# A fifth tap of a depthwise convolution moved off TensorE, half of it through an accumulating DMA

## The chip, the cores and the metric

The program runs on all 8 cores of one Trainium2 chip. Each core works on one image of the batch of 8; the cores exchange nothing. The metric is the device time in microseconds (us) of the slowest core.

## What is computed

The input x is float32, 8 x 224 x 224 x 96 (batch, rows, columns, channels). Four layers follow each other, each of this form:

```
y = relu(x)
y = depthwise_3x3(y, dw_kernel) + dw_bias          # every channel by its own 9 taps, zero padding
y = y @ pw_kernel + pw_bias                        # 1x1 convolution, 96 x 96 channels
inv = gamma * rsqrt(moving_var + 0.001)
y = y * inv + (beta - moving_mean * inv)           # norm with given statistics
```

Everything is float32, and the output has the shape of the input.

## The kernel before

**Layout.** The 96 channels are 3 groups of 32, the 224 rows are 4 bands of 56. A partition holds one channel of one band, so that 4 x 32 = 128 partitions are one *slot*, and three slots (g = 0, 1, 2) hold the whole image in the tile `img`, which stays in SBUF through all four layers. A layer is worked off in 7 strips of 8 rows (in each band), so there are 28 tasks t, and each has three depthwise units (t, g) and three pointwise outputs (t, o). A task that starts a layer is special: `starts_layer(t)`. There are 4 of these and 24 others.

**One depthwise unit** is shared by three engines. ScalarE begins a partial sum `zv` (L421 to L453) with one tap and the bias: one instruction for the even rows of the strip and one for the odd ones, 128 x 896 elements each. VectorE adds further taps (`add_tap`, L554 to L568), one instruction for each tap and row parity, multiply and add in one. TensorE does the rest of the taps in pairs of rows as matmuls with a diagonal weight (`depthwise`, L337 to L366): 8 matmuls for each "window" k, each recorded twice, so 16 records of L352. It then adds `zv` into the same PSUM tile by a product with the identity (L360 to L365, 32 records). ScalarE copies PSUM to `z` (`copy_z`, L455).

In the 24 ordinary tasks, slot 0 has 5 windows on TensorE and 6 VectorE instructions; slots 1 and 2 have 4 windows and 8 VectorE instructions, because `extra_tap` (L168) takes one more tap from TensorE there. That is 22 VectorE instructions in a task. In a starting task TensorE has 6 windows and VectorE 4 instructions in each unit (one more for a halo row after layer 0).

**Pointwise.** `pointwise` (L373) multiplies the three `z` units by the weights `pw_bn`, into which the norm's scale has been multiplied at the start of the program: TensorE spreads the scale over the partitions (L331 to L335), VectorE copies it (`keep_scale`, L532) and multiplies the weights of each layer by it (`scale_weights`, L537). ScalarE writes the output with bias and relu back into `img` (`write_out`, L464).

**Order.** `phases` (L186) gives TensorE's order: in an ordinary task depthwise (t, 0), then the three pointwise outputs of task t - 1, then depthwise (t, 1) and (t, 2). Two PSUM tiles alternate, so a phase waits until ScalarE has emptied the one of two phases before (L319). ScalarE's order follows the same phases (L485 to L505): after the copy of (t, g) for g > 0 it begins `zv` of (t + 1, g); `zv` of slot 0 is begun after the last `write_out` of the task (L505). There are three `zv` buffers (one for each slot) and four `z` buffers. VectorE goes through the units in order; consecutive instructions alternate between even and odd rows, so that none depends on the one right before it. GpSimd makes the diagonal weights at the start of each layer (L290) and sets borders to zero. SyncE's queue loads the input strips in layer 0 as `dw_done` frees their place (L234), copies halo rows between partitions at each change of layer, and stores the output strips in layer 3 (L268).

## Time and profile before

| | |
|---|---|
| median of 3 runs | 709.74 us (706.92 to 714.32) |
| the profiled execution | 706.18 us |
| its span on the slowest core (core 4) | 704.4 us |
| spans of the other cores | 679.9 to 682.2 us, and 703.8 us on core 5 |
| layers, by VectorE's work on core 4 | 14 to 178 us, 189 to 350 us, 358 to 524 us, 532 to 687 us |

The rows of this profile come from core 4, whose granted TensorE clock was 1.00 in some stretches and 0.81 in others; the other stretches can be read as those of a core that has the full clock throughout. The engines are PE (TensorE), PEld (its weight load), DVE (VectorE), ACT (ScalarE), POOL (GpSimd) and SP (SyncE). Instructions on one engine overlap a little in the records: one begins before the one ahead of it has ended, so the spacing of starts is the cost of one more instruction, not the recorded duration.

### The profile page before, as it was taken

What the parts mean: (1) busy time and instruction counts of PE and PEld (TensorE: products, weight loads), DVE (VectorE), ACT (ScalarE), POOL (GpSimd) and SP (SyncE); (2) the same over time, 40 slices, a digit from 0 to 9 for tenths busy, and PEclk for the clock granted to TensorE, in tenths of its full rate; (3) what the DMA queues carried; (4) which work ended last, traced back from release to release, by engine and by line L of the source; (5) the groups of instructions that cost most, each with busy time, mean ns of one, the idle gap of its engine ahead of it and who ended that gap; (6) DMA issues with size and microseconds to landing.
All of it is one profiled execution on the core that took longest, in us unless ns stands there. A gap on an engine that the chain in (4) does not pass through costs nothing.

```text
span 704.4 us, 29887 instructions; the slowest of 8 cores (679.9 to 704.4 us)
## 1 busy us (share of the span) xinstructions
PE 659.9 (94%) x14210; PEld 276.1 (39%) x14210; DVE 628.7 (89%) x617; ACT 488.3 (69%) x362; POOL 54.8 (8%) x23
## 2 busy tenths in 40 slices
PE   3898799999999999988999999999999999988995
PEld 1443344334334434443433443343444444443342
DVE  4899999999299899999859899999977999999991
ACT  4987777885575677767485657666759778666843
POOL 1000000006200000000900000000080000000000
PEclk9999988888888899999888888888999999999999
DMA  8734323300000000000000000000000134412444
GB/s 252 256 108 160 106 81 135 122 2 3 3 17 2 17 3 3 4 3 2 3 18 2 17 3 3 2 3 3 3 3 18 41 123 160 160 79 84 160 160 158
DMA packets 8968, 43.66 MB, mean 62 GB/s; under 512 B 1104, under 2 KB 3472, under 8 KB 8464
## 3 DMA queue, kind: packets, MB, share of 16 engines
q1 hardware_dynamic: 8704, 41.54, 16.5%
q8 instruction: 111, 1.82, 1.0%
q10 hardware_dynamic: 144, 0.23, 0.2%
q14 instruction: 9, 0.07, 0.0%
HBM read 20.86 MB, written 19.35 MB: 57 GB/s over the span
## 4 chain that ended last, share of the span: by engine, by line
PE 50%; DVE 43%; issue 3%; DMA 3%; ACT 0%; SPq 0%; ACTq 0%; DVEq 0%
DVE zv L566 42%; PE ps L352 23%; PE ps L382 12%; PE ps L389 8%; PE ps L363 7%; DMA img<-x_dram 3%; DVE img L549 0%; ACT zv L422 0%; DVE pw_bn L542 0%; SPq L232 0%; DVE img L616 0%; SPq L233 0%; DVEq L562 0%; ACTq L437 0%; ACT img L476 0%
## 5 line engine op out<-in xcount | busy, mean ns | idle before, releaser
L566 DVE SCALAR_TENSOR_TENSOR zv<-img,small,zv 128x896 f32<-128x896 f32 (+1 forms) x576 | 611.3, 1137 | 46.6 <-ACT zv L422 46.6
L352 PE MATMUL ps<-img,diag 32*64 32x448 f32 x6144 | 340.6, 582 | 12.3 <-POOL diag L292 12.3
L461 ACT ACTIVATE z<-ps 128x1792 f32<-128x1792 f32 x84 | 140.5, 1672 | 125.3 <-PE ps L363 125.3
L352 PEld LDWEIGHTS ps<-img,diag 32*64 32x64 f32 x6144 | 140.6, 140 | 204.1 <-issue 182.9
L476 ACT ACTIVATE img<-ps,bias 128x1792 f32<-128x1792 f32 x84 | 146.8, 1747 | 73.6 <-PE ps L382 45.4
L422 ACT ACTIVATE zv<-img,small 128x896 f32<-128x896 f32 (+1 forms) x168 | 179.7, 1116 | 0.3
L382 PE MATMUL ps<-z,pw_bn 32*64 32x448 f32 x2688 | 148.1, 584 | 0.0
L363 PE MATMUL ps<-zv,small 32*32 32x448 f32 x2688 | 97.3, 587 | 24.3 <-DVE zv L566 24.3
L389 PE MATMUL ps<-z,pw_bn 32*32 32x448 f32 x2688 | 96.9, 583 | 0.0
L382 PEld LDWEIGHTS ps<-z,pw_bn 32*64 32x64 f32 x2688 | 59.7, 140 | 87.1 <-issue 85.9
L292 POOL TENSOR_TENSOR diag<-small 128x384 f32<-128x384 f32 x12 | 52.0, 4350 | 344.3 <-PE ps L363 336.0
L389 PEld LDWEIGHTS ps<-z,pw_bn 32*32 32x32 f32 x2688 | 52.0, 105 | 37.3 <-issue 21.1
L363 PEld LDWEIGHTS ps<-zv,small 32*32 32x32 f32 x2688 | 23.6, 105 | 90.5 <-DVE zv L566 52.3
L418 ACT ACTIVATE img<-img 128x1800 f32<-128x1800 f32 (+1 forms) x15 | 26.7, 1777 | 1.3 <-DMA img<-x_dram 1.3
L616 DVE TENSOR_SCALAR img<-ps,bias 128x896 f32<-128x896 f32 x1 | 1.2, 1152 | 9.2 <-PE ps L382 9.2
L518 DVE TENSOR_SCALAR z<-small 128x24 f32<-128x24 f32 x1 | 0.2, 179 | 9.8 <-DMA small<-small_dram 9.8
L549 DVE TENSOR_SCALAR img<-img 128x1800 f32<-128x1800 f32 x6 | 6.6, 1092 | 1.7 <-DMA img<-x_dram 1.7
L566 DVE SCALAR_TENSOR_TENSOR zv<-halo,small,zv 128x224 f32<-128x224 f32 x18 | 8.0, 445 | 0.0
L301 POOL MEMSET halo<- 128x678 f32 x1 | 0.7, 666 | 69.5 <-DVE pw_bn L542 69.5
L408 ACT ACTIVATE z<-z 128x24 f32<-128x24 f32 x1 | 0.2, 222 | 7.6 <-DVE z L518 7.6
L309 POOL MEMSET halo<- 64x226 f32 x2 | 0.6, 281 | 58.2 <-PE ps L363 58.2
L422 ACT ACTIVATE zv<-halo,small 128x224 f32<-128x224 f32 x9 | 5.1, 561 | 0.0
(22 smaller groups left out, 10.3 us busy)
## 6 DMA issues: line engine op xcount, KB each, us to landing
out_dram<-img SPq DMA_DIRECT2D x20, 900.0 KB, 5.4
img<-x_dram SPq DMA_DIRECT2D x18, 900.0 KB, 6.0
img<-x_dram SPq DMA_DIRECT2D x3, 1125.0 KB, 11.9
out_dram<-img SPq DMA_DIRECT2D x2, 450.0 KB, 5.9
pw_bn<-pw_dram SPq DMA_DIRECT2D x1, 576.0 KB, 16.7
halo<-img SPq DMA_DIRECT2D x9, 56.0 KB, 2.6
img<-img SPq DMA_DIRECT2D x9, 56.0 KB, 2.2
halo<-img SPq DMA_DIRECT2D x3, 84.0 KB, 2.1
```

The lines of the kernel that those rows point to most:

```text
L292: nc.gpsimd.tensor_tensor(diag[:, g, :, :], ident.unsqueeze(1).broadcast_to([PARTITIONS, own, GROUP]), small[:, n:n + own].unsqueeze(2).br ...
L352: nc.tensor.matmul(ps[m % 2][pair * 2 * GROUP:(pair + 1) * 2 * GROUP, b, 0:BLK], diag[part, g, 2 * k:2 * k + 2, :].rearrange("p k o -> p ( ...
L363: last = nc.tensor.matmul(ps[m % 2][s * GROUP:(s + 1) * GROUP, b, 0:BLK], ident[part, :], zv[part, q % ZV_SLOTS, s:s + SUBS + 1:SUBS, :], ...
L382: last = nc.tensor.matmul(ps[m % 2][pair * 2 * GROUP:(pair + 1) * 2 * GROUP, s, 0:BLK], pw_bn[part, layer(t), g, 0:2 * GROUP], z_of(t, g, ...
L389: last = nc.tensor.matmul(ps[m % 2][b * GROUP:(b + 1) * GROUP, s, 0:BLK], pw_bn[part, layer(t), g, 2 * GROUP:C], z_of(t, g, b, part), **flags)
L418: nc.scalar.activation(flat_rows(g, slot, rows), flat_rows(g, slot, rows), ACT.Relu).then_inc(relu_by_scalar, 1)
L422: nc.scalar.activation(to, source, ACT.Identity, bias=columns(DW_BIAS, PAIRS + layer(t) * GROUPS + g, 1), scale=tap_weight(layer(t), g, pa ...
L461: nc.scalar.activation(z[:, q % Z_SLOTS, :, :], ps[m % 2][:, :, 0:BLK], ACT.Copy).then_inc(z_ready, 1)
L476: nc.scalar.activation(rows[:, first:first + ROWS, 1:1 + W].rearrange("p (r s) w -> p r s w", s=SUBS)[:, :, 0:subs, :], ps[m % 2][:, 0:sub ...
L549: nc.vector.tensor_scalar(flat_rows(0, slot, rows), flat_rows(0, slot, rows), 0.0, None, ALU.max).then_inc(relu_by_vector, 1)
L566: nc.vector.scalar_tensor_tensor(out=to, in0=source, scalar=tap_weight(l, g, parity, k), in1=to, op0=ALU.mult, op1=ALU.add).then_inc(zv_re ...
L616: nc.vector.tensor_scalar(rows.rearrange("p (r s) w -> p r s w", s=SUBS)[:, :, SUBS // 2:SUBS, :], ps[m % 2][:, SUBS // 2:SUBS, 0:BLK].rea ...
```

## The change

1. The fifth tap (step k = 4) leaves TensorE in slot 0 as well: `extra_tap` holds for all three slots in the 24 ordinary tasks. TensorE does 4 windows in every one of these units.
2. In all 72 of these units the even-row half of that fifth tap leaves VectorE too. ScalarE scales the input rows by the tap's weight into a buffer (`scale_tap`, one 128 x 896 instruction), and GpSimd's queue issues a DMA with an adding destination (`accum_op`) that adds this buffer to the even-row half of `zv`, SBUF to SBUF, 128 rows of 3,584 bytes (448 KB). It waits for `zv_begun` and `tap_scaled`. The buffer for slots 0 and 2 is the new tile `scaled`; for slot 1 it is half of the `z` buffer that depthwise unit (t, 0) fills later.
3. `zv` is laid out by parity, so that each half is one contiguous run for the DMA.
4. VectorE's order in a unit becomes: odd, odd, wait for the DMA, even, odd, even, odd, even. It has 7 instructions in each unit, 21 in an ordinary task.
5. ScalarE scales the tap of (t + 1, g) ahead of the copy of (t, g) for g > 0; slot 0's is scaled right ahead of `begin_zv(t + 2, 0)`. `scale_tap` waits for the DMA that last read the same buffer, and `copy_z` of slot 0 waits for the DMA of slot 1.
6. The norm's scale is applied in `write_out` as the per-partition scale of the same instruction. The spreading of the scale over the partitions, its copy, and the four multiplications of the weights are gone. The weights are loaded for two layers at the start and for one more at each change of layer.

```diff
+EXTRA_SLOTS = (0, 1, 2)
+DMA_SLOTS = (0, 1, 2)
+IN_Z = 1
...
-        zv = sb("zv", [PARTITIONS, ZV_SLOTS, ROWS, W])
+        zv = sb("zv", [PARTITIONS, ZV_SLOTS, 2, ROWS // 2, W])
+        scaled = sb("scaled", [PARTITIONS, ROWS // 2, W])
...
-        pw_bn = sb("pw_bn", [PARTITIONS, LAYERS, GROUPS, C])
+        pw = sb("pw", [PARTITIONS, 2, GROUPS, C])
         bias = sb("bias", [PARTITIONS, PAIRS])
-        scale = sb("scale", [PARTITIONS, WIDE])
-
-        work = z[:, 3, 0, 0:8 * WIDE].rearrange("p (n k) -> p n k", n=8)
-        spread = z[:, 3, 1, 0:PAIRS * GROUP].rearrange("p (k o) -> p k o", k=PAIRS)
-        ones = z[:, 3, 2, 0:PARTITIONS]
-        scale_rows = halo[:, :, :].rearrange("p g w -> p (g w)")[:, 0:LAYERS * C]
+        scale = sb("scale", [PARTITIONS, PAIRS])
...
-            return g > 0 and not starts_layer(t)
-
-        def last_step(t, g):
-
-            return 4 if extra_tap(t, g) else 3
+            return g in EXTRA_SLOTS and not starts_layer(t)
+
+        def dma_tap(t, g):
+
+            return g in DMA_SLOTS and t < TASKS and not starts_layer(t)
+
+        def dma_taps_before(t, g):
+            return sum(dma_tap(q // GROUPS, q % GROUPS) for q in range(GROUPS * t + g))
+
+        def added(g):
+            return tap_added[1 if g == IN_Z else 0]
+
+        def sharers_before(t, g):
+            return sum(dma_tap(q // GROUPS, q % GROUPS) and (q % GROUPS == IN_Z) == (g == IN_Z)
+                       for q in range(GROUPS * t + g))
+
+        def vector_steps(t, g, parity):
+
+            extra = extra_tap(t, g) and not (parity == 0 and dma_tap(t, g))
+            return list(range(first_step(t), 5 if extra else 4))
+
+        def scaled_tap(t, g):
+
+            if g == IN_Z:
+                return z[:, (GROUPS * t) % Z_SLOTS, 0:2, :].rearrange("p b (i w) -> p (b i) w", w=W)
+            return scaled[:, :, :]
...
-            sp.dma_start(pw_bn[:, :, :, :], pw_in).then_inc(pw_loaded, 16)
+            sp.dma_start(pw[:, :, :, :], pw_in[:, 0:2, :, :]).then_inc(pw_loaded, 16)
...
+                if l < LAST:
+                    sp.dma_start(pw[:, (l + 1) % 2, :, :], pw_in[:, l + 1, :, :]).then_inc(pw_loaded, 16)
...
-            pool.wait_ge(weights_ready, LAYERS)
-            nc.gpsimd.memset(halo[:, :, :], 0.0).then_inc(halo_ready, 1)
+            nc.gpsimd.memset(halo[:, :, :], 0.0).then_inc(borders_ready, 1)
+
+            def add_scaled_taps(t):
+
+                for g in range(GROUPS):
+                    if dma_tap(t, g):
+                        pool.wait_ge(zv_begun, pieces_before(GROUPS * t + g) + 1)
+                        pool.wait_ge(tap_scaled, dma_taps_before(t, g) + 1)
+                        pool.dma_start(zv[:, (GROUPS * t + g) % ZV_SLOTS, 0, :, :].rearrange("p r w -> p (r w)"),
+                                       scaled_tap(t, g).rearrange("p r w -> p (r w)"),
+                                       accum_op=ALU.add).then_inc(added(g), 16)
+
+            for t in range(1, STRIPS):
+                add_scaled_taps(t)
...
+                for t in range(STRIPS * l + 1, STRIPS * (l + 1)):
+                    add_scaled_taps(t)
...
-            def spread_scale():
-
-                pe.wait_ge(ones_ready, 1)
-                pe.wait_ge(spread_ready, 1)
-                nc.tensor.matmul(ps[1][:, 0, 0:PAIRS * GROUP], ones[0:GROUP, :],
-                                 spread[0:GROUP, :, :].rearrange("p k o -> p (k o)"), start=True, stop=True
-                                 ).then_inc(scale_spread, 1)
...
-                                                zv[part, q % ZV_SLOTS, s:s + SUBS + 1:SUBS, :],
+                                                zv[part, q % ZV_SLOTS, s % 2, s // 2:s // 2 + 3:2, :],
...
-                if m == 1:
-                    pe.wait_ge(rows_kept, 1)
                 if kind == "pw" and starts_layer(t):
-                    pe.wait_ge(weights_ready, layer(t) + 1)
+                    pe.wait_ge(pw_loaded, 16 * max(1, layer(t)))
...
+                if g == 0 and IN_Z is not None and dma_tap(t, IN_Z):
+                    act.wait_ge(added(IN_Z), 16 * (sharers_before(t, IN_Z) + 1))
                 nc.scalar.activation(z[:, q % Z_SLOTS, :, :], ps[m % 2][:, :, 0:BLK], ACT.Copy
                                      ).then_inc(z_ready, 1)
+
+            def scale_tap(t, g):
+
+                if not dma_tap(t, g):
+                    return
+                l, n, count = layer(t), strip(t), sharers_before(t, g)
+                input_ready(act, t, g)
+                if count > 0:
+                    act.wait_ge(added(g), 16 * count)
+                if g == IN_Z and t > 1:
+                    act.wait_ge(pw_done, GROUPS * (t - 1))
+                nc.scalar.activation(scaled_tap(t, g),
+                                     image(slice(0, PARTITIONS), g, slot_in(l, ROWS * n), ROWS // 2, 2, ROW_DX[4]),
+                                     ACT.Copy, scale=tap_weight(l, g, 0, 4)).then_inc(tap_scaled, 1)
...
-                    bias=bias[:, l * GROUPS + o:l * GROUPS + o + 1]).then_inc(out_written, 1)
+                    bias=bias[:, l * GROUPS + o:l * GROUPS + o + 1],
+                    scale=scale[:, l * GROUPS + o:l * GROUPS + o + 1]).then_inc(out_written, 1)
 
             for g in range(GROUPS):
                 relu_input(0, g)
                 begin_zv(0, g)
             for m, (kind, t, g) in enumerate(PHASES):
                 if kind == "dw":
+                    if g > 0 and not ends_layer(t):
+                        scale_tap(t + 1, g)
                     copy_z(m, t, g)
                     if layer(t) == 0 and g + 1 < GROUPS:
                         relu_input(strip(t) + 1, g + 1)
+                    if g == 0 and starts_layer(t):
+                        scale_tap(t + 1, 0)
                     if not ends_layer(t) and (g > 0 or starts_layer(t)):
                         begin_zv(t + 1, g)
                 else:
@@ -502,6 +543,7 @@
                         else:
                             begin_zv(t + 1, 2)
                     elif g == out_order(t)[-1] and not ends_layer(t + 1):
+                        scale_tap(t + 2, 0)
                         begin_zv(t + 2, 0)
...
-            nc.vector.tensor_tensor(spread[:, :, :], ident.unsqueeze(1).broadcast_to([PARTITIONS, PAIRS, GROUP]),
-                                    scale[:, 0:PAIRS].unsqueeze(2).broadcast_to([PARTITIONS, PAIRS, GROUP]),
-                                    ALU.mult).then_inc(spread_ready, 1)
             link(nc.vector.tensor_tensor(work[:, 2, :], columns(PW_BIAS), columns(MEAN), ALU.subtract))
             link(nc.vector.tensor_tensor(work[:, 3, :], work[:, 2, :], scale[:, :], ALU.mult))
-            nc.vector.tensor_tensor(bias[:, :], work[:, 3, PAIRS:WIDE], columns(BETA, PAIRS, PAIRS), ALU.add).then_inc(bias_ready, 1)
-            def keep_scale():
-
-                dve.wait_ge(scale_spread, 1)
-                nc.vector.tensor_copy(scale_rows, ps[1][:, 0, 0:LAYERS * C]).then_inc(rows_kept, 1)
-
-            def scale_weights(l):
-                if l == 0:
-                    dve.wait_ge(rows_kept, 1)
-                    dve.wait_ge(pw_loaded, 16)
-                row = scale_rows[:, l * C:(l + 1) * C].unsqueeze(1).broadcast_to([PARTITIONS, GROUPS, C])
-                nc.vector.tensor_tensor(pw_bn[:, l, :, :], pw_bn[:, l, :, :], row, ALU.mult).then_inc(weights_ready, 1)
...
+            def begun_at(t, g, parity, part):
+
+                before = pieces_before(GROUPS * t + g)
+                if parity == 0:
+                    return before + (2 if part else 1)
+                return before + pieces(t) - (0 if part or halo_parity(t) != 1 else 1)
...
+                if dma_tap(t, g):
+                    piece(1, steps[1][0])
+                    piece(1, steps[1][1])
+                    dve.wait_ge(added(g), 16 * (sharers_before(t, g) + 1))
+                    for later, k in zip(steps[1][2:] + [None], steps[0]):
+                        piece(0, k)
+                        if later is not None:
+                            piece(1, later)
+                else:
+                    for k in steps[1]:
+                        piece(0, k)
+                        piece(1, k)
 
             dve.wait_ge(borders_ready, 1)
             for t in range(TASKS):
                 for g in range(GROUPS):
                     sum_taps(t, g)
-                    if t == 0 and g == 0:
-                        keep_scale()
-                    if g == 0 and layer(t) == 0:
+                    if layer(t) == 0 and g == (1 if t == 0 else 0):
                         relu_input(strip(t) + 1)
-                    if t == 0 and g == GROUPS - 1:
-                        scale_weights(0)
-                    if t == 2:
-                        scale_weights(g + 1)
```

## Rows read from the trace of the kernel before

**Rows 1.** Span and granted clock of two cores; columns are span, mean TensorE clock.
```profile
core 0: 681.5 us, clock 0.990
core 4: 704.4 us, clock 0.911
```

**Rows 2.** Page, part 1: busy time, share of the span, instructions.
```profile
PE 659.9 (94%) x14210; PEld 276.1 (39%) x14210; DVE 628.7 (89%) x617; ACT 488.3 (69%) x362; POOL 54.8 (8%) x23
```

**Rows 3.** Page, part 2: granted clock in tenths, 40 slices of 17.6 us.
```profile
PEclk9999988888888899999888888888999999999999
```

**Rows 4.** Two stretches of core 4: length, busy per engine, clock, DMA share, GB/s.
```profile
426.00:451.00 25.00, 25.00 (x500) 9.92 (x496) 23.39 (x23) 16.43 (x13) 0.00 (x0) 0.81 0.01 3
600.00:625.00 25.00, 22.26 (x545) 10.12 (x561) 25.00 (x25) 16.45 (x13) 0.00 (x0) 1.00 0.29 113
```

**Rows 5.** Chain that ended last, core 4: start, length, what.
```profile
432.28 4.79 PE ps L352 x80
...
541.38 120.61 DVE zv L566 x117
```

**Rows 6.** Timeline of VectorE, core 4: start, length, instructions merged.
```profile
12.35 0.18 DVE L523 TENSOR_SCALAR z<-z 128x24 f32<-128x24 f32 x1
12.57 0.30 DVE L524 RECIPROCAL z<-z 128x24 f32<-128x24 f32 x1
...
547.09 140.34 DVE L566 SCALAR_TENSOR_TENSOR zv<-img,small,zv 128x896 f32<-128x896 f32 x132
```

**Rows 7.** Groups by line and shape: busy us, mean ns of one, idle before.
```profile
L566 DVE SCALAR_TENSOR_TENSOR zv<-img,small,zv 128x896 f32<-128x896 f32 x558 | 596.1, 1144 | 35.0 <-ACT zv L422 35.0
L352 PE MATMUL ps<-img,diag 32*64 32x448 f32 x6144 | 340.6, 582 | 12.3 <-POOL diag L292 12.3
```

**Rows 8.** Timelines of ScalarE and TensorE, core 4, at either clock.
```profile
609.19 1.76 ACT L476 ACTIVATE img<-ps,bias 128x1792 f32<-128x1792 f32 x1 [0.50 <-PE ps L382]
610.85 2.15 ACT L422 ACTIVATE zv<-img,small 128x896 f32<-128x896 f32 x2
...
600.35 1.05 PE L363 MATMUL ps<-zv,small 32*32 32x448 f32 x32 [1.34 <-DVE zv L566]
...
424.11 2.15 ACT L422 ACTIVATE zv<-img,small 128x896 f32<-128x896 f32 x2
...
449.19 1.12 ACT L422 ACTIVATE zv<-img,small 128x896 f32<-128x896 f32 x1
...
427.14 3.94 PE L352 MATMUL ps<-img,diag 32*64 32x448 f32 x64
...
432.21 4.86 PE L352 MATMUL ps<-img,diag 32*64 32x448 f32 x80
437.00 1.26 PE L363 MATMUL ps<-zv,small 32*32 32x448 f32 x32
```

**Rows 9.** DMA issues: count, KB each, median us from issue to landing.
```profile
out_dram<-img SPq DMA_DIRECT2D x20, 900.0 KB, 5.4
img<-x_dram SPq DMA_DIRECT2D x18, 900.0 KB, 6.0
...
halo<-img SPq DMA_DIRECT2D x9, 56.0 KB, 2.6
```

**Rows 10.** Timeline of GpSimd, core 4.
```profile
9.87 2.41 POOL L292 TENSOR_TENSOR diag<-small 128x384 f32<-128x384 f32 x3 [8.32 <-DMA small<-small_dram]
81.82 0.67 POOL L301 MEMSET halo<- 128x678 f32 x1 [69.53 <-DVE pw_bn L542]
...
334.08 17.09 POOL L292 TENSOR_TENSOR diag<-small 128x384 f32<-128x384 f32 x2 [120.27 <-PE ps L363]
```

**Rows 11.** Timelines of VectorE and ScalarE at the start, core 4.
```profile
21.91 1.10 DVE L549 TENSOR_SCALAR img<-img 128x1800 f32<-128x1800 f32 x1 [1.73 <-DMA img<-x_dram]
22.92 8.59 DVE L566 SCALAR_TENSOR_TENSOR zv<-img,small,zv 128x896 f32<-128x896 f32 x8
...
25.65 1.70 ACT L418 ACTIVATE img<-img 128x1800 f32<-128x1800 f32 x1 [1.33 <-DMA img<-x_dram]
```

More of the change, by code:

```diff
@@ L100, in conv_stack @@
         zv_partial = sem("zv_partial")
+        tap_scaled = sem("tap_scaled")
+        tap_added = [sem("tap_added_own"), sem("tap_added_z")]
         zv_ready = sem("zv_ready")
@@ L149, in tap_weight, with columns @@
             return small[:, n:n + 1]
-        def columns(kind, first=0, count=WIDE):
-            return small[:, kind * WIDE + first:kind * WIDE + first + count]
+        def columns(kind, first=0, count=PAIRS):
+            return small[:, kind * PAIRS + first:kind * PAIRS + first + count]
         def halo_parity(t):
@@ L287, in _ @@
         def _(pool):
-            nc.gpsimd.memset(ones[:, :], 1.0).then_inc(ones_ready, 1)
             def diagonals(l, g):
@@ new lines, in piece @@
+                        add_tap(t, g, parity, k, zv[:, slot, parity, :, :],
+                                image(everything, g, slot_in(l, ROWS * n), ROWS // 2, 2, dx))
+                    elif parity == 0 and halo_parity(t) == 0:
+                        add_tap(t, g, 0, k, zv[:, slot, 0, 1:ROWS // 2, :],
+                                image(everything, g, even + 2, ROWS // 2 - 1, 2, dx))
+                        add_tap(t, g, 0, k, zv[:, slot, 0, 0, :], halo[:, g, dx:dx + W])
+                    elif parity == 0:
+                        add_tap(t, g, 0, k, zv[:, slot, 0, :, :], image(everything, g, even, ROWS // 2, 2, dx))
+                    elif halo_parity(t) == 1:
+                        add_tap(t, g, 1, k, zv[:, slot, 1, 0:ROWS // 2 - 1, :],
+                                image(everything, g, odd, ROWS // 2 - 1, 2, dx))
+                        add_tap(t, g, 1, k, zv[:, slot, 1, ROWS // 2 - 1, :], halo[:, g, dx:dx + W])
+                    else:
+                        add_tap(t, g, 1, k, zv[:, slot, 1, :, :], image(everything, g, odd, ROWS // 2, 2, dx))
@@ L617, in _ @@
                                     ps[m % 2][:, SUBS // 2:SUBS, 0:BLK].rearrange("p s (r w) -> p r s w", w=W),
-                                    bias[:, LAST * GROUPS + o:LAST * GROUPS + o + 1], None, ALU.add
+                                    scale[:, LAST * GROUPS + o:LAST * GROUPS + o + 1],
+                                    bias[:, LAST * GROUPS + o:LAST * GROUPS + o + 1], ALU.mult, ALU.add
                                     ).then_inc(tail_written, 1)
```

74 lines of the change are left out of this document (27 added, 47 removed).

## The prediction, made before the changed kernel was run

> **What bounds the kernel now.** I read first the spans and clocks: the cores run the same program, but core 4, with a mean granted clock of 0.91, needs 23 us more than core 0 with 0.99 [rows 1]. So TensorE's clock still matters. The busy shares of core 4, PE 94% and DVE 89% [rows 2], do not say which of the two limits. The stretches do: at the granted clock of 0.81 TensorE is busy 25 of 25 us and VectorE 23.4; at 1.00 VectorE is busy 25 of 25 and TensorE 22.3 [rows 4]. The chain of waits agrees: TensorE's pieces in the first kind of stretch, VectorE's without a break in the other, 120.6 us in one of them [rows 5].
>
> So an ordinary task costs the larger of two sums. **VectorE:** 132 instructions take 140.34 us, 1.063 us each [rows 6]; 22 of them are 23.39 us, and one relu of the input (21.91 to 22.92 [rows 11]) comes on top in layer 0, 24.4. **TensorE at 0.81:** from one begin of slot 0 to the next, 424.11 to 449.19, 25.08 us [rows 8]. By the clock in 40 slices (8 is 0.81) [rows 3], held against the layers' times in the table, core 4's 24 ordinary tasks divide like this: in layer 0 about three at full clock and three at 0.81, in layers 1 and 2 seven at 0.81 and five at full clock, in layer 3 six at full clock.
>
> **The change, part by part.**
> *TensorE* loses one window in slot 0, 16 records. The x80 group takes 4.86 us and the x64 group 3.94 [rows 8], so 0.92 us: 25.08 becomes 24.16. At full clock it is no limit (24 x 16 records x 340.6/6144 = 21 us in all, beside VectorE) [rows 7].
> *VectorE* has 21 instructions for 22: 22.32 us. Its second instruction in each of the 72 units now depends on the first. Between linked small instructions the trace shows a start 0.04 us after the end of the one before (12.35 + 0.18 to 12.57) [rows 6]; 1.144 + 0.04 instead of 1.063 is 0.12 us, 0.37 for a task. New floor: 22.7 us, in layer 0 23.7.
> *ScalarE* gets 3 more instructions of the 128 x 896 kind, 1.13 us each, 1.03 as spacing (2.15 for two) [rows 8]. It is busy 16.4 of 25 us [rows 4], so 19.5 afterwards; in layer 0, with two relus of 1.70 [rows 11], near 22.9 of 23.7. That is covered, barely in layer 0; without the cover its excess would be paid one for one. Applying the norm's scale in the write costs nothing: the first tap has a scale and a bias from a column too and takes 1.13 us for 896 elements, where the write takes 1.76 for 1792 [rows 8].
> *The start:* VectorE waited 1.73 us for the second strip before it could go on at 22.92 [rows 11]. It now does unit (0, 1) first, and the copy (0.6) and four weight products (0.4 each) are gone, 4 to 5 us together. But slot 1's relu ends at 27.35, and after it stand a new scaling (1.03) and the two begins (2.15) for unit (1, 0), so that VectorE starts that unit at 30.5 and not at 31.9: I count 1.5 us. Lower bound 0, upper bound 5.
> *Halo and queues:* GpSimd's zeroing of the halo moves ahead of its wait; nothing waits for it until layer 1. SyncE's queue gets a weight load at each change of layer, behind the halo copies, needed a layer later. The diagonals of the next layer stand behind the layer's last accumulating DMA, which VectorE needs earlier anyway. Nothing for each.
>
> **The DMA is the open term.** Call D the time from the end of the even-row begin to VectorE's release. Slot 0 is the tight one, because its scaling, its begin, the DMA, the sum, the product with the identity and three pointwise outputs follow each other in one ring:
> scaling 1.04, even begin 1.12, D, then even, odd, even, odd, even (4 x 1.063 + 1.15 = 5.40), 0.05 to TensorE, and from the identity product to the next free ScalarE 10.50 at full clock (600.35 to 610.85), 12.19 at 0.81 (437.00 to 449.19) [rows 8].
> The ring takes 18.1 + D or 19.8 + D. It is hidden while D is below 4.6 us (22.7 - 18.1) or 4.4 (24.16 - 19.8). Slots 1 and 2 have two and three times that slack: their begins come one and two units of VectorE before use. The wait of `copy_z` of slot 0 for slot 1's DMA comes two VectorE units after slot 1's last sum, 15.1 us; less the identity product (1.05), the copy (1.7), two scalings (2.1), the even begin (1.1) and some 2 us by which the sums run ahead, it costs nothing while D is below 7.
>
> No row has an accumulating DMA or one that GpSimd issued. A 56 KB copy within SBUF lands in 2.6 us and a 900 KB store in 5.4, a load in 6.0 [rows 9]. Between the first two a plain copy of 448 KB takes 3.9. An adding copy reads its destination besides, so it moves up to twice the bytes, which is the 900 KB row, 5.4. Bounds 2.6 and 7 (a load of 6.0 plus a microsecond for the other queue); I take the middle of 3.9 and 5.4, 4.6. In layer 3 the DMA engines are 0.3 busy with image strips [rows 4], and layer 0's strips are as large [rows 9]; a DMA that meets a running transfer shares with it: I add 0.3 of its data part of 2.2, so D is 5.3.
>
> The Trainium skill, page "DMA: Bandwidth & Descriptors", section "Anatomy of one DMA — SWDGE (gpsimd) path", gives 2.0 us plus the bytes over 436 GB/s, an estimate of 3.1 us for 448 KB and of 4.1 with the destination read as well; by it the DMA would be hidden in the middle layers, and the result would be the second case below. No row of this trace shows it.
>
> **The sum on core 4:** layer 0, full clock: 3 x (24.4 - 23.7) = -2.1; at 0.81 the ring has 19.8 + 5.3 = 25.1, as before, 0. Layers 1 and 2: 5 x (23.39 - 22.7) = -3.5 and 7 x (25.08 - 24.4) = -4.8. Layer 3: 18.1 + 5.3 = 23.4, as before, 0. Start -1.5. Together -11.9 us of 704.4, 1.7%. The execution profiled took 706.18, half a per cent below the median of 709.74; 1.7% off the median is **698 us**.
>
> **The rivals.**
> *The DMA is short (D under 4, also beside other traffic).* Then VectorE's and TensorE's floors hold everywhere: 3 x 0.7 + 3 x 0.92 + 5 x 0.7 + 7 x 0.92 + 6 x 0.7 + 1.5 = 20 us, 689 us. For it: the 2.6 us row and its 0.01 DMA share in the middle layers. Against: it must read, add and write back.
> *The DMA is long, and slower is the result.* One mechanism: the ring of slot 0. It decides from D = 5.3 in the full-clock tasks (18.1 + D over 23.39) and 5.3 at 0.81 (over 25.08), 6.3 in layer 0's full-clock tasks. With D = 6 in all layers: -0.9 + 2.2 in layer 0, 12 x 0.7 = 8.5 in the middle, 6 x 0.7 = 4.2 in layer 3, -1.5: +12.5 us, **722 us**; with D = 7 some 24 more, 747. For it: 900 KB loads take 6.0 us, and in layers 0 and 3 a strip's transfer starts at the very event (the end of a depthwise phase, or of a write) that precedes the DMA. Against: D is hidden on two of three slots.
> *It lands in between, D about 5 to 5.6,* and what TensorE and VectorE save is eaten by the ring: within 1%, about 706.
> *GpSimd cannot issue while VectorE runs.* The trace shows this for its products: two diagonals take 17.09 us where three took 2.41 with VectorE idle, and they end at 351.2, 1.5 us after VectorE's work of layer 1 (the table); but a memset beside busy VectorE takes 0.67 us [rows 10], so what is kept out is reading, not writing. If making the DMA's descriptors were kept out as well, the DMA would start only once VectorE idles at its wait: 4.6 us of stall in each of 72 units, 330 us less some 20, about 1,020 us. The Trainium skill, page "SBUF — State Buffer", section "Who interferes with whom", has a VectorE instruction with two SBUF inputs keep out only GpSimd's reads, and one in a two-port mode all of GpSimd, the making of descriptors too. By that rule only layer 0's relu (1.10 us for 1800 elements, faster per element than the taps [rows 11]) could hold a DMA up, an estimate of 6.6 us at most for the six of them; no row shows that yet.
>
> **How the numbers follow.** Chances: the forecast (D 4 to 5) 0.31; short DMA 0.24; in between 0.19; long DMA 0.21; issue kept out 0.05. What a measurement here can tell from no change is about 1%. Faster by over 1%: the short case and nearly all of the forecast, 0.53. Within 1%: the middle case and the forecast's edge, 0.21. Slower: 0.26. The range reaches down to the short DMA with the upper bound at the start (3.5 us more: 686), and a little lower because the length of the stretches at 0.81 can differ (each task there costs about 1.7 us more than one at full clock), 682; upwards to D a little over 6, 726. Outside it lies most of the long tail, some 0.15.
>
> **What would show it right or wrong.** In the new trace: 21 VectorE instructions in 22.7 us wherever it does not wait; x64 groups of L352 in every ordinary unit; VectorE's idle time before its third instruction of slot 0 put down to the DMA (none or little in the middle layers, some in layers 0 and 3), and none in slots 1 and 2; landing near 4.6 us. The diagonal rows of GpSimd should stay as they are. It would be wrong if D is off by more than 0.7 us, if VectorE waits in slots 1 or 2, or if ScalarE is busy without a break in layer 0 and `copy_z` comes late there.

## The result, and the profile after

The changed kernel takes 740.08 us (median of 4 runs, 739.67 to 742.47), the kernel before in all its runs 712.03. The ratio is 1.038, 95% interval 1.031 to 1.046: **slower**, where the prediction had 698 us and a range that ended at 726. (The comparison leaves out runs in which a die was held back, one of the kernel before's among them.) The profiled execution has a span of 738.0 us on core 0, against 704.4 of before [rows 1, 2].

In the changed kernel's lines L376 is the windows with a diagonal weight, L385 the product with the identity, L411 and L404 the pointwise outputs, L602 VectorE's sum, L496 the scaling, L442 the begin, L483 the copy to `z` and L512 the write.

From the page of the changed kernel; parts 1, 2, 5 and 6, read as in the rows of before:

```profile
PE 624.4 (85%) x13824; PEld 266.4 (36%) x13824; DVE 611.8 (83%) x587; ACT 558.8 (76%) x434; POOL 75.9 (10%) x94
...
PEclk9988989889999999999899999999899989998999
...
L602 DVE SCALAR_TENSOR_TENSOR zv<-img,small,zv 128x896 f32<-128x896 f32 (+1 forms) x552 | 596.5, 1143 | 99.7 <-DMA zv<-scaled 59.0
...
L512 ACT ACTIVATE img<-ps,bias,scale 128x1792 f32<-128x1792 f32 x84 | 154.4, 1838 | 75.4 <-PE ps L411 46.3
...
L411 PE MATMUL ps<-z,pw 32*32 32x448 f32 x2688 | 115.8, 698 | 0.0
...
zv<-scaled POOLq DMA_DIRECT2D x48, 448.0 KB, 4.5
...
img<-x_dram SPq DMA_DIRECT2D x18, 900.0 KB, 7.4
```

Both engines that bounded the kernel have less to do, PE 624 us for 660 and DVE 612 for 629 [rows 2], and both are idle more. VectorE is idle 99.7 us before its sums, 59 of them put down to the DMA from `scaled`; by its timeline these waits are slot 0's. The median landing is 4.5 us, as forecast (4.6). L411, slot 1's pointwise output, has become slower per matmul, 698 ns for 583, though nothing in it was changed.

Where the time went follows from the end of VectorE's last sum in each layer, before and after: layer 0 178.3 and 205.2, layer 1 349.7 and 373.4, layer 2 523.8 and 545.0, layer 3 687.4 and 719.9. So layer 0 lost 26.9 us, layers 1 and 2 gained 3.2 and 2.5, layer 3 lost 11.3, and 1.1 were lost behind it; together 33.6. The prediction had -3.6, -8.3, 0 and 0.

The gain of layers 1 and 2 cannot be put down to the change. The figures of before are those of core 4, which ran part of these layers at 0.81; core 0 of the changed kernel has no such stretch. Core 0 of the kernel before, with a mean clock of 0.99 [rows 1], ended its layers at 178.1, 340.2, 502.4 and 664.5 us. Held against it, the same core lost 27, 6, 9 and 13 us in the four layers, and 56.5 us in its whole span (681.5 to 738.0). Cores differ in layer 0: core 3 of the changed kernel ended it at 196.9 us, core 0 at 205.2.

**The ring in a middle layer.** The chain of waits of the changed kernel, core 0, layer 1 (start, length, what):

```profile
296.62 1.03 ACT scaled L496
297.65 1.04 ACT zv L442
298.69 0.28 issue
298.97 4.18 DMA zv<-scaled
303.15 0.02 issue
303.18 5.41 DVE zv L602 x5
...
308.64 1.43 PE ps L385 x32
310.07 4.10 PE ps L411 x95
314.17 4.78 PE ps L404 x96
...
320.72 1.03 ACT scaled L496
```

This is the ring that the prediction wrote down, closed on itself: 24.10 us. From the end of the begin to VectorE's release it is 0.28 + 4.18 + 0.03 = 4.49 us, so the term D = 4.6 was right. But from the identity product to the next scaling it is 12.08 (308.64 to 320.72), not 10.50. The windows of the same core say why (length, busy of each engine, clock, DMA share, GB/s):

```profile
308.00:310.00 2.00, 1.36 (x40) 0.64 (x48) 1.96 (x3) 0.79 (x1) 0.86 (x1) 0.79 0.17 32
310.00:312.00 2.00, 2.00 (x55) 1.20 (x63) 2.00 (x3) 1.67 (x1) 0.00 (x0) 0.50 1.05 197
312.00:314.00 2.00, 2.00 (x64) 0.73 (x33) 2.00 (x3) 0.00 (x0) 0.00 (x0) 0.86 0.04 8
314.00:316.00 2.00, 2.00 (x51) 0.95 (x48) 2.00 (x3) 1.79 (x1) 0.00 (x0) 1.00 0.00 0
```

TensorE had waited 2.43 us for slot 0's sum, and then runs at a granted clock of 0.50, which is 1.2 GHz, for some 3 us, just where the ring passes through it. In the kernel before this wait was 1.34 us and the product that followed took 1.05 [rows 8].

Core 3 of the same execution has the ring with and without the fall, TensorE's timeline in layer 1:

```profile
251.50 1.05 PE L385 MATMUL ps<-zv,small 32*32 32x448 f32 x32 [2.57 <-DVE zv L602]
252.28 3.26 PE L411 MATMUL ps<-z,pw 32*32 32x448 f32 x96
...
274.19 1.81 PE L385 MATMUL ps<-zv,small 32*32 32x448 f32 x32 [2.51 <-DVE zv L602]
275.68 4.07 PE L411 MATMUL ps<-z,pw 32*32 32x448 f32 x96
...
298.38 1.81 PE L385 MATMUL ps<-zv,small 32*32 32x448 f32 x32 [2.49 <-DVE zv L602]
```

Up to 274 us its clock is 1.00, and from one identity product to the next the ring takes 22.69 us (251.50 to 274.19), the predicted floor. Then the clock falls to 0.50, and the next ring takes 24.19 us (274.19 to 298.38). The waits are nearly the same, 2.57 and 2.51 us: a wait of this length is followed by the lower clock in most tasks, not in all.

**The ring in layer 0.** The same chain there, and the timeline of SyncE's queue beside it:

```profile
88.36 10.97 DMA zv<-scaled
99.34 0.03 issue
99.36 3.35 DVE zv L602 x4
...
104.82 1.81 PE ps L385 x32
```

```profile
88.42 0.33 SPq L256 DMA_DIRECT2D img<-x_dram  x1
...
92.64 0.33 SPq L256 DMA_DIRECT2D img<-x_dram  x1
```

The adding DMA goes at 88.36 and lands after 10.97 us. Two input strips of 900 KB each start 0.06 and 4.3 us after it. Five of VectorE's six waits of this kind in the layer are 5.1 to 8.2 us each, the last is 1.6. TensorE waits 9 us behind the one shown, and its clock falls here as well. ScalarE is held too: slot 2's scaling uses the same buffer and waits 4.2 us for this DMA, 16 us in the layer. What a buffer of its own would give back was not tried.

### The profile page after: what moved, and what is told of

It reads as the page before. It is cut to its first block, busy times and chain, and to the rows that moved or that the text cites. A ratio compares the mean times of both kernels' runs of the same rounds, so it can differ in the third digit from the quotient of the medians.

```text
span 738.0 us, 29401 instructions; the slowest of 8 cores (719.8 to 738.0 us)
## 1 busy us (share of the span) xinstructions
PE 624.4 (85%) x13824; PEld 266.4 (36%) x13824; DVE 611.8 (83%) x587; ACT 558.8 (76%) x434; POOL 75.9 (10%) x94
## 4 chain that ended last, share of the span: by engine, by line
PE 41%; DMA 21%; DVE 17%; ACT 11%; issue 8%; SPq 0%; ACTq 0%
DMA zv<-scaled 19%; PE ps L404 17%; DVE zv L602 17%; PE ps L411 14%; PE ps L385 6%; ACT zv L442 5%; PE ps L376 3%; ACT scaled L496 3%; DMA img<-x_dram 3%; ACT img L512 1%; ACT z L483 1%; SPq L249 0%; DVE img L660 0%; SPq L250 0%; ACT z L496 0%
## 5 line engine op out<-in xcount | busy, mean ns | idle before, releaser
L602 DVE SCALAR_TENSOR_TENSOR zv<-img,small,zv 128x896 f32<-128x896 f32 (+1 forms) x552 | 596.5, 1143 | 99.7 <-DMA zv<-scaled 59.0
L376 PE MATMUL ps<-img,diag 32*64 32x448 f32 x5760 | 295.2, 541 | 11.4 <-ACT img L438 11.4
L512 ACT ACTIVATE img<-ps,bias,scale 128x1792 f32<-128x1792 f32 x84 | 154.4, 1838 | 75.4 <-PE ps L411 46.3
L483 ACT ACTIVATE z<-ps 128x1792 f32<-128x1792 f32 x84 | 138.8, 1652 | 70.9 <-PE ps L385 70.9
L376 PEld LDWEIGHTS ps<-img,diag 32*64 32x64 f32 x5760 | 123.9, 130 | 174.3 <-issue 136.8
L385 PE MATMUL ps<-zv,small 32*32 32x448 f32 x2688 | 102.7, 623 | 95.4 <-DVE zv L602 95.4
L442 ACT ACTIVATE zv<-img,small 128x896 f32<-128x896 f32 (+1 forms) x168 | 179.6, 1116 | 0.3
L404 PE MATMUL ps<-z,pw 32*64 32x448 f32 x2688 | 134.5, 539 | 0.0
L411 PE MATMUL ps<-z,pw 32*32 32x448 f32 x2688 | 115.8, 698 | 0.0
L326 POOL DMA_DIRECT2D zv<-scaled x48 | 41.4, 863 | 472.2 <-ACT zv L442 472.2
L404 PEld LDWEIGHTS ps<-z,pw 32*64 32x64 f32 x2688 | 56.8, 131 | 76.8 <-issue 76.2
L411 PEld LDWEIGHTS ps<-z,pw 32*32 32x32 f32 x2688 | 62.4, 119 | 56.6 <-issue 41.5
L385 PEld LDWEIGHTS ps<-zv,small 32*32 32x32 f32 x2688 | 23.3, 108 | 156.4 <-DVE zv L602 117.5
L496 ACT ACTIVATE scaled<-img,small 128x896 f32<-128x896 f32 x48 | 49.8, 1037 | 18.5 <-DMA zv<-scaled 18.5
L496 ACT ACTIVATE z<-img,small 128x896 f32<-128x896 f32 x24 | 24.8, 1032 | 0.0
L310 POOL TENSOR_TENSOR diag<-small 128x384 f32<-128x384 f32 x12 | 11.2, 941 | 57.6 <-PE ps L385 50.0
L602 DVE SCALAR_TENSOR_TENSOR zv<-halo,small,zv 128x224 f32<-128x224 f32 x18 | 8.0, 447 | 0.0
```

Of the source, the lines that this page charges most:

```text
L310: nc.gpsimd.tensor_tensor(diag[:, g, :, :], ident.unsqueeze(1).broadcast_to([PARTITIONS, own, GROUP]), small[:, n:n + own].unsqueeze(2).br ...
L326: pool.dma_start(zv[:, (GROUPS * t + g) % ZV_SLOTS, 0, :, :].rearrange("p r w -> p (r w)"), scaled_tap(t, g).rearrange("p r w -> p (r w)") ...
L376: nc.tensor.matmul(ps[m % 2][pair * 2 * GROUP:(pair + 1) * 2 * GROUP, b, 0:BLK], diag[part, g, 2 * k:2 * k + 2, :].rearrange("p k o -> p ( ...
L385: last = nc.tensor.matmul(ps[m % 2][s * GROUP:(s + 1) * GROUP, b, 0:BLK], ident[part, :], zv[part, q % ZV_SLOTS, s % 2, s // 2:s // 2 + 3: ...
L404: last = nc.tensor.matmul(ps[m % 2][pair * 2 * GROUP:(pair + 1) * 2 * GROUP, s, 0:BLK], pw[part, layer(t) % 2, g, 0:2 * GROUP], z_of(t, g, ...
L411: last = nc.tensor.matmul(ps[m % 2][b * GROUP:(b + 1) * GROUP, s, 0:BLK], pw[part, layer(t) % 2, g, 2 * GROUP:C], z_of(t, g, b, part), **f ...
```

## The experiments

Three theories. **Theory 1:** the loss runs through slot 0's ring alone; the DMAs of slots 1 and 2 are hidden. **Theory 2:** layer 0's part of it comes from the adding DMA meeting the input loads. **Theory 3:** TensorE's wait for slot 0's sum costs its clock, and so lengthens the ring. The rivals: ScalarE's added work or the write with a scale costs, adding DMAs cost in any slot, or the ring is long for another reason. The first four kernels ran on one chip, the next four on a second, the last four on a third; the kernel before took 694.2, 694.5 and 694.2 us there. The changed kernel was timed again on the third chip alone, so that differences to its 733.6 us are across chips for the first eight.

**Slots 1 and 2 only.**

```diff
-EXTRA_SLOTS = (0, 1, 2)
-DMA_SLOTS = (0, 1, 2)
+EXTRA_SLOTS = (1, 2)
+DMA_SLOTS = (1, 2)
```

> Slot 0 as in the kernel before (5 windows on TensorE, 6 VectorE instructions, no DMA); slots 1 and 2 keep the scaled tap and the adding DMA. Theory 1 (the loss comes from slot 0's ring: scaling, begin, DMA, sum, identity product, three pointwise outputs, write): without it an ordinary task is VectorE's 20 instructions, 20 x 1.063 + 2 x 0.12 = 21.5 us at full clock (20.9 on TensorE), 25.1 where the clock is 0.81. With the division of before, 14 tasks gain 1.8 us: about 685 us, 0.96 of before. VectorE shows no wait for a DMA. Rival (any adding DMA costs: slots 1 and 2 wait for theirs too, or copy_z of slot 0 waits for slot 1's, above all in layer 0): VectorE or ScalarE wait for the DMA in slots 1 and 2, 705 us or more.

Measured: 688.6 us, median of 8 (674.5 to 742.7), before 694.2. Repeated on the third chip:

> The kernel with DMAs in slots 1 and 2 only, unedited, beside the changed kernel on one chip, since its times varied with the clock before (674 to 700 us). It is now bound by TensorE: 20.9 us a task at full clock, 25.1 at 0.81. Faster than before by 1 to 3%, the slowest core set by the stretches at 0.81; faster than the changed kernel by 6 to 8%. If slots 1 and 2 had a hidden cost it would be no faster than the kernel before.

Measured: 688.6 us, median of 4 (685.0 to 693.7), before 694.2: 0.8% faster, just short of the 1 to 3% expected, and 6% faster than the changed kernel there. The page of the first run has TensorE as the bound, 95% busy, and its cores' spans spread from 643 to 673 us with clocks from 0.995 down to 0.944. VectorE waits 4.5 us for slot 1's DMA in the first ordinary task of layer 0 and 2.4 to 2.7 us in each later one (25.0 us a task), and up to 1.9 elsewhere. Theory 1 holds in the main; the rival is right in layer 0.

**Slot 0's tap on VectorE.**

```diff
-DMA_SLOTS = (0, 1, 2)
+DMA_SLOTS = (1, 2)
```

> All three slots keep the fifth tap off TensorE, but slot 0's even-row half is done by VectorE and not by a DMA: 8 + 7 + 7 = 22 VectorE instructions, as many as before, and TensorE's window stays removed. Theory 1 (slot 0's ring): the ring is gone, a task takes VectorE's 23.6 us at full clock, 24.2 where the clock is 0.81; layer 0 about 24.6; total 700 to 708 us, no slower than before. Rival (the loss comes from ScalarE's added work and the write with a scale, not from the ring): stays above 725 us.

Measured: 701.4 us (700.7 to 702.7), before 694.2. The only difference to the changed kernel is who adds slot 0's even-row half, and it is worth about 32 us against the changed kernel's 733.6 on the third chip. VectorE no longer waits within the ordinary tasks of layers 1 to 3, where its timeline has

```profile
203.70 143.02 DVE L602 SCALAR_TENSOR_TENSOR zv<-img,small,zv 128x896 f32<-128x896 f32 x132
```

which is 22 instructions in 23.8 us, 0.4 more than in the 140.34 us for the same number before [rows 6], of which the two dependent starts explain 0.27; in layer 0 some waits of up to 3.3 us remain. So the write's scale and ScalarE's added work are not the loss. It is 1.0% slower than before.

**Loads held back.**

```diff
                         sp.wait_ge(dw_done, GROUPS * (n - 2) + g + 1)
+                        if g > 0 and dma_tap(n - 1, 0):
+                            sp.wait_ge(added(0), 16 * (sharers_before(n - 1, 0) + 1))
```

> The changed kernel, but in layer 0 SyncE's queue starts the input strips of slots 1 and 2 only after slot 0's adding DMA has landed. Theory 2 (layer 0 loses 27 us since two 900 KB loads begin at the moment of that DMA and share the 16 engines with it, 11 us to land instead of 4.5): landing falls to 4.5 us, a task of layer 0 from 30.8 to about 24.5 us, total about 715 us. Rival (ScalarE, which has two relus more in layer 0, is late there, and the DMA's long landing is only part of it): layer 0 stays over 28 us a task, total 730 or more.

Measured: 734.9 us (732.2 to 757.5). This was a miss: two waits of one task on VectorE's timeline show it.

```profile
63.03 5.40 DVE L604 SCALAR_TENSOR_TENSOR zv<-img,small,zv 128x896 f32<-128x896 f32 x5 [1.48 <-DMA zv<-scaled]
...
76.53 12.97 DVE L604 SCALAR_TENSOR_TENSOR zv<-img,small,zv 128x896 f32<-128x896 f32 x12 [4.84 <-DMA zv<-z]
```

Slot 0's wait falls from 8.2 us to 1.5 in this task, so the loads were its cause there; but the held loads now meet slot 1's DMA, whose median landing in the layer rises from 7.9 to 9.1 us, and VectorE waits 4.8 us there. The layer keeps about 30 us a task in its first half. In layer 0 the transfers have to go somewhere; moving them moves the wait.

**TensorE kept busy.**

```diff
-                first = 0 if starts_layer(t) else 2 if extra_tap(t, g) else 1
+                first = 0 if starts_layer(t) or g == 0 else 2 if extra_tap(t, g) else 1
```

> The changed kernel, but TensorE does two windows more in slot 0 of ordinary tasks (6 instead of 4), taps that are added elsewhere already, so the output counts them twice; VectorE, ScalarE and the DMAs are unchanged. Theory 3 (TensorE waits 2.4 us for slot 0's sum, and its granted clock then falls to 0.5 for about 3 us just in the ring's identity product and first pointwise output, 1.5 us on the ring): with 1.6 us of matmuls in the wait it shrinks under 1 us, the clock stays at 1.00, the ring falls from 24.1 to about 22.7 us; in layers 1 to 3 some 18 x 1.3 us less, about 716 us, faster with more work. Rival (the ring is long for another reason, the clock does not matter): same as the changed kernel, 740 us, or slower.

Measured: 733.4 us (731.1 to 733.9), no clear gain in the total, since the slowest core, 4, ran at 0.90. But another core answers the question. On core 6, whose clock was 0.97 on average, VectorE's and TensorE's timelines in layer 1, and a window:

```profile
221.82 113.54 DVE L602 SCALAR_TENSOR_TENSOR zv<-img,small,zv 128x896 f32<-128x896 f32 x105 [1.04 <-DMA zv<-scaled]
```

```profile
272.66 1.05 PE L385 MATMUL ps<-zv,small 32*32 32x448 f32 x32 [1.00 <-DVE zv L602]
273.44 3.26 PE L411 MATMUL ps<-z,pw 32*32 32x448 f32 x96
...
295.35 1.05 PE L385 MATMUL ps<-zv,small 32*32 32x448 f32 x32 [1.01 <-DVE zv L602]
```

```profile
274.00:276.00 2.00, 2.00 (x85) 1.29 (x64) 2.00 (x3) 1.55 (x1) 0.00 (x0) 1.00 0.89 164
```

With 1.5 us more matmuls TensorE waits 1.0 us, its clock stays at 1.00, L411 takes 3.26 us for 4.52, and the ring closes in 22.69 us (272.66 to 295.35) without a wait of VectorE in five tasks: the predicted floor of 22.7. With core 3 of the changed kernel, where the same ring takes 22.69 or 24.19 us by the clock alone, Theory 3 is shown for the middle layers. The repair does not reach every task: on this core the tasks of layer 2 take 23.0 to 24.4 us and those of layer 3 24.1 to 25.2, though the clock falls to 0.50 only once and twice there. In layer 3 the chain of waits has DMAs that land after 5.2 to 5.4 us, beside the stores, and a pointwise output (L404) of 5.6 us for 4.8 at full clock, which stays unexplained.

**The norm's part alone.**

```diff
-EXTRA_SLOTS = (0, 1, 2)
-DMA_SLOTS = (0, 1, 2)
+EXTRA_SLOTS = (1, 2)
+DMA_SLOTS = ()
```

> The change without any adding DMA: slots 1 and 2 have their fifth tap on VectorE as before, slot 0 keeps its window on TensorE; what is left is the norm's scale in the write, the smaller weight load, the layout of zv by parity and the new order at the start. Prediction's step: the start gains 1.5 us and the scale in the write costs nothing. Since the changed kernel's trace shows the write at 1.84 us instead of 1.76, I now expect 84 x 0.08 = 7 us more ScalarE time, hidden: total 2 us below the kernel before, ratio 0.995 to 1.0. Rival (the later write is on TensorE's path through the PSUM tiles): 1.005 to 1.01.

Measured: 689.6 us (689.2 to 689.9), before 694.5: 4.8 us less, more than expected. VectorE starts the third task's 22 instructions at 59.09, where in the profile of before the step of the same place began at 63.93: the start alone gives it.

**A copy in place of the sum.**

```diff
-                                       accum_op=ALU.add).then_inc(added(g), 16)
+                                       ).then_inc(added(g), 16)
```

> The changed kernel with the DMA copying instead of adding (the same 448 KB, queue and waits; what stood in the even half of zv is overwritten, so one tap and the bias are missing there). Theory (an adding copy reads its destination besides and so moves more): landing falls from 4.4 us to about 3.5 in layers 1 and 2, slot 0's ring by 0.9. Rival (the queue and the writing set the time): landing stays at 4.2 to 4.5. In layer 0, if the adding DMA suffers by the bytes it moves beside the loads, its median of 7.4 falls under 6; if by waiting for the loads, it stays.

Measured: 702.0 us (median of 3, 696.8 to 717.3). Its issues on the page:

```profile
zv<-scaled POOLq DMA_DIRECT2D x48, 448.0 KB, 2.9
```

So the adding is 1.5 us of the 4.4 (0.9 was expected), and the ring in layer 1 falls to VectorE's sum, 137.69 us for 126 instructions or 22.95 a task. In layer 0 slot 0 and 2 land in 3.2 us at the median and slot 1 in 5.8 (5.1 and 7.9 adding), and the waits for slot 0 fall to 3.4 to 5.1 us: both the bytes and the loads count there.

**Layer 0 as before.**

```diff
-            return g in EXTRA_SLOTS and not starts_layer(t)
+            return g in (EXTRA_SLOTS if layer(t) > 0 else (1, 2)) and not starts_layer(t)
...
-            return g in DMA_SLOTS and t < TASKS and not starts_layer(t)
+            return layer(t) > 0 and g in DMA_SLOTS and t < TASKS and not starts_layer(t)
```

> The changed kernel, but in layer 0 the taps are shared out as in the kernel before (slot 0 with 5 windows, slots 1 and 2 with the fifth tap on VectorE, no DMA there). Theory 2 (27 us of the loss are the adding DMAs of layer 0 beside the input loads): layer 0 takes 24.4 us a task again and ends at about 178 us, total 740 - 27 = 713 us; layers 1 to 3 unchanged with a ring of about 24.2 us. Rival (layer 0's loss comes from ScalarE, from the write's scale or from the order at the start): total stays above 728.

Measured: 706.7 us, median of 700.9, 701.5, 711.9 and 740.9. In its profile layer 0 runs as before, 24.38 us a task (83.59 to 107.97 in VectorE's timeline), and VectorE's last sum of it ends at 172.8. Against the changed kernel's 733.6 on the third chip that is 27 us for layer 0, as expected, and 32 by its two lowest runs. Theory 2 is shown as far as "the DMAs of layer 0" goes. What is left of the two lowest over the norm's part alone (701.2 - 689.6 = 12 us) is the ring in layers 1 to 3.

**Slots 1 and 2, and in layer 0 slot 2 alone.**

```diff
-            return g in DMA_SLOTS and t < TASKS and not starts_layer(t)
+            return g in ((1, 2) if layer(t) > 0 else (2,)) and t < TASKS and not starts_layer(t)
```

(with `EXTRA_SLOTS = (1, 2)`)

> Adding DMAs only where they have slack: slots 1 and 2 in layers 1 to 3, slot 2 alone in layer 0; slot 0 as in the kernel before. In layer 0 the run with slots 1 and 2 waited 2.5 us a task for slot 1's DMA (25.0 us a task). By theory 2 slot 2 alone has the slack for a landing of 8 us: 21 VectorE instructions and the relu, 23.5 us a task, so about 8 us less than that run, 0.96 to 0.97 of before where the clock allows. Rival (in layer 0 any adding DMA beside the loads costs more than the instruction it saves): no better than the run with slots 1 and 2.

Measured: 689.3 us, median of 11 (686.2 to 690.1), before 694.5: 0.7% faster. In layer 0 it does what it should:

```profile
83.54 22.53 DVE L602 SCALAR_TENSOR_TENSOR zv<-img,small,zv 128x896 f32<-128x896 f32 x21
```

that is 21 instructions and the relu in 23.45 us a task, with no wait after one of 1.8 us at the start and a median landing of 5.4 us. But the total is that of the norm's part alone. Its chain is 93% TensorE; cores 4 to 7 have spans of 654 to 658 us at 0.95, cores 0 and 1 685 to 687 at 0.90. The slowest core sets the time, and it is bound by TensorE at a cut clock, where slot 0's window was left.

**Half the bytes.**

```diff
-                        pool.dma_start(zv[:, (GROUPS * t + g) % ZV_SLOTS, 0, :, :].rearrange("p r w -> p (r w)"),
-                                       scaled_tap(t, g).rearrange("p r w -> p (r w)"),
+                        pool.dma_start(zv[:, (GROUPS * t + g) % ZV_SLOTS, 0, 0:2, :].rearrange("p r w -> p (r w)"),
+                                       scaled_tap(t, g)[:, 0:2, :].rearrange("p r w -> p (r w)"),
```

> The changed kernel, but each adding DMA covers half of its rows (224 KB instead of 448; the other half of the scaled tap is missing from the output). It splits the landing into a fixed part and one that goes with the bytes. Seen so far: 4.2 to 4.4 us adding, 2.9 us copying. Theory (the adding itself is per byte: reading the destination too): landing about 3.1 us, slot 0's ring near VectorE's floor of 22.7 us in layers 1 and 2. Rival (adding costs a fixed 1.5 us more): about 3.8 us.

Measured: 700.4 us (699.3 to 702.2), and from the DMA issues of layers 1 and 2, where nothing else runs, and of the first tasks of layer 3:

```profile
zv<-scaled POOLq DMA_DIRECT2D x27, 224.0 KB, 3.2
```

3.2 us against 4.3 to 4.5 for the whole: 1.2 us for each 224 KB, and about 2.0 fixed. If the copy has the same fixed part, its 2.9 has 0.9 for 448 KB, where the sum has 2.4. So adding costs per byte, some two and a half times the copy, and not a fixed amount. The ring closes as expected: VectorE does 86 instructions of layer 1 in 93.08 us without a wait, 22.7 for 21.

**The changed kernel again.**

> The changed kernel itself, unedited, so that it stands on the same chip as the experiments. Same loss as first measured: ratio 1.03 to 1.05 to the kernel before. If the loss depended on the chip or its clock, the ratio would differ by more than that.

Measured: 733.6 us (729.8 to 738.3), before 694.2: ratio 1.057, outside the interval of the first measurement. Both kernels were faster here, the kernel before by 18 us, the changed one by 6.5. The loss is therefore not the same on every chip. In the kernel before, core 4 of the first chip took 704 us at a mean clock of 0.91; the slowest cores here took 692 at 0.90. So the mean clock does not explain it, and the cause stays open. The faster cores are alike on both, 680 to 682 us.

**Both repairs.**

```diff
-                first = 0 if starts_layer(t) else 2 if extra_tap(t, g) else 1
+                first = 0 if starts_layer(t) or (g == 0 and layer(t) > 0) else 2 if extra_tap(t, g) else 1
```

(with layer 0 as before)

> Both repairs at once: layer 0 as in the kernel before, and in layers 1 to 3 two more windows on TensorE in slot 0 (taps counted twice in the output). If theories 2 and 3 together are the whole loss, cores with a granted clock near 1.0 take 24.4 us a task in layer 0 and the predicted floor of 22.7 us in layers 1 to 3, a span of about 675 us; cores held at 0.81 take 26 us a task there (24.16 + 2 x 0.92) and gain nothing, so the slowest core may stay near 700. Rival (something else still costs in the ring): 24 us a task at full clock too.

Measured: 706.5 us (median of 9, 705.4 to 743.2); spans 684 to 695 us on cores 4 to 7 at 0.94, 703 on cores 0 to 3 at 0.90. No core reached 675. On core 6 four tasks of layer 1 follow each other in 23.1 to 23.3 us, others, there and in layer 3, still take 24 to 25, and at 0.90 nearly all do. That TensorE's added work is paid back by cuts of its clock is argued from these clocks, not shown. The two repairs together remove the loss of layer 0 and part of the ring's; what remains is not told apart further.

## Why the prediction was wrong, step by step

- **What bounds the kernel, VectorE's floor.** Held: 22.7 us a task were predicted and are met where the ring allows it (22.69 with TensorE kept busy). The dependent second instruction starts 1.20 us after the first (2.34 us for the two, where two independent ones take 2.21), against 1.18 assumed.
- **ScalarE.** The step "applying the norm's scale costs nothing" missed: the write takes 1.838 us, 0.09 more than the 1.747 on the page of before, 7.6 us in all. It argued by the first tap, which has both operands already, and so could not see what one more costs. It is hidden. The Trainium skill, page "ScalarE: Activation LUTs", section "What ACT_TABLE_LOAD costs", has a figure for it: each operand that comes from a column adds about 93 ns. The two traces agree, 91 ns.
- **The start.** Mis-sized: 1.5 us predicted, 4.8 measured with the norm's part alone, at the upper bound of 5. In the changed kernel the first DMA takes it back: VectorE starts unit (1, 0) at 28.9 and then waits 5.3 us.
- **D in the middle layers.** Held in the main: 4.49 us for 4.6 in the task shown; slot 0's DMA lands after 4.2 to 4.8 us in ten tasks of twelve and 5.7 to 5.8 in the other two. Its make-up did not: the copy is 2.9 us where I had worked out 3.9 between rows of another queue and of HBM transfers, and adding costs 1.5 more. The Trainium skill, page "DMA: Bandwidth & Descriptors", section "Anatomy of one DMA — SWDGE (gpsimd) path", gives by its fit estimates of 3.1 us for the copy and 4.1 for twice the bytes: the measured 2.9 and 4.4 lie within 0.3 of both. Yet the consequence drawn from D, that the DMA would be hidden in the middle layers, failed with the next point.
- **The ring's fixed part.** This step failed most widely, in all four layers: 10.50 us from the identity product to the next scaling, taken at full clock, measured 12.08 in the task shown. The working used the matmul durations of a kernel in which TensorE waited 1.3 us at this place. It did not ask what the longer wait, which follows from the prediction's own numbers (a window less before it, one sum more on VectorE), does to the clock. 1.6 us in a ring that had nothing to spare made most tasks there 24.1 to 24.7 us, where the forecast had 22.7 at full clock, and 23.39 was the kernel before. The layers' sum (-8.3 us forecast, -5.7 measured) hides this: it gave seven of these tasks 24.4 us at a clock of 0.81, and core 0 had no such stretch. The Trainium skill, page "TensorE: Matmul & The Clock Gate", section "HAM oscillation — how this bites in real kernels", describes the pattern: a matmul stream that waits for a DMA at every step starts each step at the lower clock. The trace agrees for most tasks, with 0.50 after the wait, here a wait for VectorE's sum.
- **D in layers 0 and 3.** This step failed most in layer 0, and held in layer 3. I added 0.3 of the data part, 0.7 us, as if the DMA met other traffic by chance, although the rival below it says that the strips start at the very event that precedes the DMA. Measured in layer 0: up to 11.7 us, 7.4 at the median of all slots; 26.9 us lost in the layer, 27 to 32 by the run without its DMAs. Slot 0's own DMA lands there after 8.5 to 11.7 us in five tasks of six. In layer 3, with stores in place of loads, it lands after 4.9 to 5.8 us, so that D is near the 5.3 forecast; the one task whose clock stayed at 1.00 took 23.31 us (650.03 to 673.34), for the 23.4 forecast, and the others 24.8 to 26.0. So in layer 3 too it was the ring's fixed part that failed.
- **The rivals.** The slower one named the right place, the ring of slot 0, but made D = 6 everywhere; in truth slot 0's DMA landed after 4.2 to 5.8 us in 18 tasks and 8.5 to 11.7 in five of the other six. Its chance of 0.21 came from the size of D alone. "GpSimd cannot issue" did not happen: its 72 issues take 0.86 us each beside a busy VectorE. By the Trainium skill, page "SBUF — State Buffer", section "Who interferes with whom", a VectorE instruction with two inputs in SBUF keeps out only GpSimd's reads, and the trace agrees for the issues. The sign that GpSimd's diagonals stay as they are missed (last section). That slots 1 and 2 are hidden held in the changed kernel, where slot 0's wait covers them; with no DMA in slot 0 VectorE waited for slot 1's, 2.4 to 4.5 us in layer 0 and up to 1.9 behind it.

## What to carry to other kernels

Write out the closed chain that a new transfer is put into, and give each member the duration it has in the new order, not in the old: an engine that waits longer in the ring may come back slower. A transfer whose trigger is the same event as another's meets it every time; price the meeting in full, not by the share of busy time. And when an adding DMA has to be placed, give it to the unit with the most units between its start and its use: here the same DMA cost about 32 us in slot 0 and hardly a wait in slot 2.

## What the runs showed of the hardware

- An adding DMA of 448 KB within SBUF, issued by GpSimd, lands in 4.4 us at the median where nothing else runs (4.2 to 5.8), a plain copy in 2.9, an adding one of half the size in 3.2.
- Beside two 900 KB loads from HBM the same DMA takes up to 11.7 us; the loads slow down too, from a median of 6.0 [rows 9] to 7.4 us. Beside stores of the same size slot 0's takes 4.9 to 5.8 us.
- TensorE's granted clock was 0.50 (1.2 GHz) for some 3 us after a wait of 2.4 to 2.6 us in most tasks, not in all, and stayed at 1.00 (2.4 GHz) after waits of 1.0 and 1.3 us. In the kernel with more matmuls the tasks of layer 1 took 22.7 us on a core at full clock, for 24.1.
- GpSimd's products (L310) waited out VectorE's whole run before [rows 10] and take 0.94 us on average in the changed kernel, some of them inside a run of VectorE's, whose longest instruction then takes 1.76 us for 1.15. This goes with the new order in a unit, whose second instruction depends on the first. With the old order and no DMA (the norm's part alone) two products again take 15.2 to 17.2 us. With layer 0 as before, three take 17.95 us at its end and each one later 0.8 to 1.0. With slot 0's tap on VectorE one takes 1.55 us within 132 instructions that never wait. Why the order lets them in is not shown.
